# Attention scores from two-part queries and keys, 64 rows per head, two heads on opposite halves of the partitions

## The chip, the cores and the metric

The kernel runs on 1 core of one Trainium2 chip. The metric is the device time of one execution in microseconds (us). Engines are named as in the profile: TensorE (PE; its weight loads PEld), VectorE (DVE), ScalarE (ACT), GpSimd (POOL) and SyncE (SP), which here only issues DMAs.

## What is computed

One transformer-like block on x of shape [2, 2048, 256] (two sequences, called batches here), in float32:

```python
x = x + attention(layernorm(x), Wq, Wk, Wv)      # 16 heads of 16, causal, softmax
x = x + ternary_linear(layernorm(x), weight)
x = x + mixture(layernorm(x), ...)               # 8 experts, top 2, gated conv
x = x + ternary_linear(layernorm(x), weight)

scores = einsum('bhsd,bhtd->bhst', q, k) / sqrt(16)
scores = where(causal, scores, -inf)
out = einsum('bhst,bhtd->bhsd', softmax(scores), v)
```

## The kernel before, in words

**Projection** (`phase_project`). Eight steps of 512 tokens. In each, TensorE transposes the normalized tokens, projects queries and keys into four PSUM banks (L447, six matmuls of 512 columns each, on operands cut into a high and a low half of type fp32r), then the values (L458). A float32 query or key is then cut into three bfloat16 parts: ScalarE copies the first (L359), VectorE takes the rest (L408), ScalarE copies the second (L366), GpSimd takes the third (L382). SP stores the parts to DRAM (`qk_parts`, L336). GpSimd also computes the inverse roots of the normalization three steps ahead (`root_of`, L147 to L163), and VectorE applies them (L174). In the sixth step SP issues the twelve loads of the first group of batch 0 (`load_qk`, L226) between its stores.

**Attention** (`phase_attention`). Heads are taken in four groups of 4; one group of both batches is a *turn*: three turns are passes of a loop, the fourth is written out after it. The queries and keys of a group stand in `q[b]`, `k[b]`, 4 heads side by side, with 96 rows of split products (6 pairs of parts by 16), and 12 more rows with which the row maximum is subtracted within the matmul. Every engine follows one list written by `attention_order`; its steps are:

- `max`: for 128 queries and up to 512 keys, the scores of a pair of heads (L720, two matmuls of 96 rows into two PSUM banks), a mask added by a 128-row matmul where the block is diagonal (L723), then one VectorE reduction of both banks (L842). Two slots, so a step waits for the reduction two steps back.
- `negate`, `lift`, `place`: VectorE combines the maxima, GpSimd cuts them into three bfloat16 parts (`cut_max`, L668 to L671), TensorE transposes them (L731), VectorE copies them out of PSUM (L855) and into the extra rows of `q[b]` (L860). A block's maximum steps run 32 steps ahead of its scores.
- `score`: for 128 keys and up to 512 queries of one head, one matmul of 108 rows (L764), on the diagonal followed by a mask of 128 rows (L767); ScalarE takes the exponential (L818). Three banks, so a score waits for the exponential three scores back.
- `value`: the four heads' probabilities times values, four float32 matmuls side by side on 32 columns each (L782).

A *tile* is 128 keys by 512 queries of four heads: per tile 4 scores and one value group, with two or so maximum steps between. The list puts 2 scores and a maximum step, then the value group of the tile before, then the other 2 scores and the rest. A turn has 80 tiles (32 of them diagonal), 320 scores (128 masked), 160 maximum steps (64 masked), 8 lifts; the last turn has 128 maximum steps, because no group follows whose first 32 it would do.

Meanwhile SP and GpSimd prepare expert weights (`expand_piece`, L273 to L276, a piece every third tile), GpSimd copies values (L661), and SP, when a batch's last value of a turn is done, loads that batch's next group (L226, twelve DMAs of 256 KB). After attention come the feed-forward, the router, the experts and the second feed-forward, which the change does not touch.

## Time and profile before

| | |
|---|---|
| median of 3 runs | 2102.65 us (2101.76 to 2106.93) |
| the profiled execution | 2106.66 us, its span 2104.8 us |
| TensorE busy over the span | 1827.7 us (87%) |
| VectorE | 1180.5 us (56%) |
| GpSimd | 1067.2 us (51%) |
| ScalarE | 965.9 us (46%) |
| first projection matmul, first attention matmul, first score, last score | 21.86, 130.49, 170.4, 1151.7 us |

The span runs from the first to the last instruction that the profiler recorded; the 1.9 us around it are start and end. Shares of the span are averages over stages that have different limits: attention lies between 130 and 1152 us.

### The profile page before, as it was taken

The numbers are of one execution on the slowest core, as the hardware profiler recorded it, in microseconds if no ns is written. First come the engines' busy times: TensorE is split into PE (matmuls) and PEld (weight loads), VectorE is DVE, ScalarE is ACT, GpSimd is POOL, SyncE is SP. The second block draws the span as 40 slices with busy tenths as digits, with TensorE's granted clock in tenths as the row PEclk, the third lists the DMA queues.
The fourth block names the chain that finished last, engine by engine and source line by source line (L and its number), as shares of the span: only waits on it lengthen the run. The fifth ranks groups of instructions, "written<-read, shape, count | busy, mean of one in ns | idle before, by whom it ended". The sixth has DMA issues, their size and how long they took to land. (4 is left out here: it accounts for less than half of the span.)

```text
span 2104.8 us, 37364 instructions
## 1 busy us (share of the span) xinstructions
PE 1827.7 (87%) x11313; PEld 1116.9 (53%) x11313; DVE 1180.5 (56%) x1522; ACT 965.9 (46%) x1862; POOL 1067.2 (51%) x1632
## 2 busy tenths in 40 slices
PE   6858999879997899999998572699999999999965
PEld 5723333333332333333332552588888888888855
DVE  6658777667875778778783645233333333333325
ACT  4514665546665566665666530233333333333324
POOL 5524434343242533535435637566666666666625
PEclk9968999989998999999999765799999999999987
DMA  4495264452635526365322730225335563544323
GB/s 160 136 155 126 83 112 154 100 139 84 116 127 112 140 81 121 119 114 152 118 96 70 289 123 1 63 64 179 84 69 195 189 195 68 191 122 140 69 65 115
DMA packets 115235, 254.47 MB, mean 121 GB/s; under 512 B 16142, under 2 KB 63956, under 8 KB 110932
## 3 DMA queue, kind: packets, MB, share of 16 engines
q1 hardware_dynamic: 88924, 205.50, 35.0%
q0 software_dynamic: 26128, 46.59, 9.7%
q8 instruction: 108, 1.77, 0.4%
q14 instruction: 75, 0.61, 0.1%
HBM read 167.06 MB, written 84.97 MB: 120 GB/s over the span
## 5 line engine op out<-in xcount | busy, mean ns | idle before, releaser
L818 ACT ACTIVATE at_probs<-at_ps_s 128x512 f32<-128x512 f32 (+3 forms) x1280 | 597.8, 535 | 426.8 <-PE at_ps_s L767 222.4
L842 DVE TENSOR_REDUCE at_mx<-at_ps_m 128x2 f32<-128x1024 f32 (+3 forms) x640 | 658.1, 1061 | 199.2 <-PE at_ps_m L720 102.6
L720 PE MATMUL at_ps_m<-at_k,at_q 96*128 96x512 bf16 (+3 forms) x1280 | 369.7, 362 | 61.8 <-issue 20.6
L764 PE MATMUL at_ps_s<-at_q,at_k 108*128 108x512 bf16 (+3 forms) x1280 | 372.2, 358 | 35.8 <-issue 13.8
L1464 PE MATMUL mx_ps_x<-w_buf,mx_h_hi 128*128 x1136 | 363.0, 401 | 0.0
L1423 POOL DMA_INDIRECT mx_got<-xn_d,rows_g x284 | 272.3, 959 | 94.7 <-issue 86.2
L782 PE MATMUL at_ps_o<-at_probs,at_v 128*32 128x512 f32 (+3 forms) x2560 | 303.2, 546 | 5.0 <-ACT at_o_t L826 3.9
L764 PEld LDWEIGHTS at_ps_s<-at_q,at_k 108*128 108x128 bf16 x1280 | 108.6, 98 | 363.0 <-ACT at_probs L818 251.1
L1464 PEld LDWEIGHTS mx_ps_x<-w_buf,mx_h_hi 128*128 128x128 f32 x1136 | 208.3, 188 | 44.5
L1464 PE MATMUL mx_ps_x<-w_buf,mx_h_lo 128*128 x568 | 224.8, 396 | 0.0
L668 POOL TENSOR_TENSOR at_nm<-at_nm,at_zero 128x16 bf16<-128x16 f32 x32 | 7.1, 221 | 397.0 <-DVE at_nm L848 397.0
L720 PEld LDWEIGHTS at_ps_m<-at_k,at_q 96*128 96x128 bf16 x1280 | 115.4, 100 | 171.5 <-DVE at_mx L842 49.6
L1590 DVE TENSOR_TENSOR mx_a_lo<-mx_ps_a,mx_a_hi 128x512 fp32r<-128x512 f32 x71 | 49.1, 692 | 215.3 <-ACT mx_a_hi L1560 215.3
L1435 POOL DMA_INDIRECT res_d<-mx_y,rows_s x71 | 114.9, 1618 | 61.0 <-ACT mx_y L1538 25.4
L1546 ACT ACTIVATE mx_x_act<-mx_x_in 128x512 f32<-128x512 f32 x71 | 44.9, 632 | 218.3 <-DVE mx_x_in L1579 218.3
L1569 DVE TENSOR_TENSOR mx_h_lo<-mx_ps_h,mx_h_hi 128x1024 fp32r<-128x1024 f32 x71 | 86.9, 1224 | 92.8 <-ACT mx_h_hi L1531 92.8
L276 POOL TENSOR_TENSOR ex_out<-ex_piece,ex_out 128x512 fp32r<-128x512 f32 x96 | 124.5, 1297 | 7.5
L1560 ACT ACTIVATE mx_a_hi<-mx_ps_a 128x512 fp32r<-128x512 f32 x71 | 42.5, 598 | 186.0 <-PE mx_ps_a L1489 186.0
L1428 POOL DMA_INDIRECT mx_w_slot<-w_d,rows_w x71 | 66.9, 943 | 110.2 <-ACT mx_y L1538 108.3
L1464 PEld LDWEIGHTS mx_ps_x<-w_buf,mx_h_lo 128*128 128x128 f32 x568 | 107.0, 188 | 26.0
L1531 ACT ACTIVATE mx_h_hi<-mx_ps_h 128x1024 fp32r<-128x1024 f32 x71 | 72.9, 1026 | 96.7 <-PE mx_ps_h L1457 96.0
L1579 DVE TENSOR_TENSOR mx_x_in<-mx_ps_x,b_buf 128x512 f32<-128x512 f32 x71 | 49.1, 691 | 116.8 <-PE mx_ps_x L1464 116.8
(202 smaller groups left out, 2794.4 us busy)
## 6 DMA issues: line engine op xcount, KB each, us to landing
wexp<-ex_out SPq DMA_DIRECT2D x96, 512.0 KB, 2.9
w_buf<-wexp SPq DMA_DIRECT2D x32, 1536.0 KB, 14.6
ex_raw<-win_t SPq DMA_DIRECT2D x80, 256.0 KB, 4.6
ex_taps<-taps_t SPq DMA_DIRECT2D x64, 256.0 KB, 4.3
qk_parts<-pj_part SPq DMA_DIRECT2D x32, 384.0 KB, 2.7
at_q<-qk_parts SPq DMA_DIRECT2D x48, 256.0 KB, 8.9
at_k<-qk_parts SPq DMA_DIRECT2D x48, 256.0 KB, 18.4
mx_got<-xn_d,rows_g POOLq DMA_INDIRECT x284, 2.8
```

The lines of the kernel that those rows point to most:

```text
L276: pool.tensor_tensor(lo, prod, hi.bitcast(F32), ALU.subtract).then_inc(env["piece_done"], 1)
L720: ins = pe.matmul(ps_m[:, slot, i, 0:width], qb[b][0:QK_ROWS, h, rows:rows + P], kb[b][0:QK_ROWS, h, ch * 512:ch * 512 + width], start=Tru ...
L764: ins = pe.matmul(ps_s[:, s % S_BANKS, 0:width], kb[b][0:S_ROWS, h, u * P:(u + 1) * P], qb[b][0:S_ROWS, h, q0:q0 + width], start=True, sto ...
L782: ins = pe.matmul(ps_o[32 * h:32 * h + 32, j * P:512], vb[b][:, u, h, :], probs[:, v % 2, h, 0:512 - j * P], start=(u == 0), stop=(u == 4 ...
L818: act.activation(probs[:, unit % 2, h, 0:width], ps_s[:, s % S_BANKS, 0:width], ACT.Exp, scale=SCORE_SCALE).then_inc(exped, 1)
L842: dve.tensor_reduce(mx[:, q % 2, qt, 2 * pair:2 * pair + 2, ch], ps_m[:, slot, :, 0:width], AX.X, ALU.max).then_inc(slot_read, 1)
L1423: pool.indirect_dma_start(got[b % NG][:, i * EMB:(i + 1) * EMB], None, xn_d, bass.IndirectOffsetOnAxis(rows_g[:, b:b + 1], 0), element_off ...
L1428: pool.indirect_dma_start(w_slot[b % 4][:], None, w_d, bass.IndirectOffsetOnAxis(rows_w[:, b:b + 1], 0)).then_inc(w_got[b % 4], 16)
L1435: pool.indirect_dma_start(res_d, bass.IndirectOffsetOnAxis(rows_s[:, b:b + 1], 0), y[b % 2][:], None, compute_op=ALU.add).then_inc(y_added ...
L1464: ins = pe.matmul(out, a[:, h[0], h[1]], z, start=first and k == 0, stop=last and k == 2)
L1531: act.activation(h_hi[:, b % 2], ps_h[:], ACT.Copy).then_inc(h_high, 1)
L1569: dve.tensor_tensor(h_lo[:, b % 2], ps_h[:], h_hi[:, b % 2].bitcast(F32), ALU.subtract).then_inc(h_low, 1)
```

## The change

Queries and keys are cut into two fp32r parts instead of three bfloat16 parts, and the product is made of three pairs of parts instead of six. A head takes 64 partitions: 16 for the maximum rows (8 used; the others are zero) and 48 for the products. Heads with an even number stand on partitions 0 to 63, odd ones on 64 to 127. The two matmuls of a maximum step, and neighbouring scores, therefore read opposite halves of the partitions; in a maximum step both are now issued before the two masks. The masks stay bfloat16 matmuls of 128 rows. Second and third parts (L366, L382) go, VectorE writes the low half itself. All loads of queries and keys, and of the constant rows, move from SP's queue to GpSimd's: for group 0 of batch 0 in twelve pieces of 512 tokens behind the store of each of the first four projection steps, otherwise fourteen DMAs (`fetch_group`) when the batch's last value of a turn is done.

```diff
-SPLIT_Q = (0, 0, 0, 1, 1, 2)
-SPLIT_K = (0, 1, 2, 0, 1, 0)
+SPLIT_Q = (0, 0, 1)
+SPLIT_K = (0, 1, 0)
+PAIRS = GRP // 2
+HALF_P = P // 2
+MAX_ROWS = 2 * GRP
+LIFT_ROWS = HALF_P + MAX_ROWS
...
+def load_rows(eng, env, qk_parts, t, b, g, at, n):
+    buf, split = ((env["q"][b], SPLIT_Q), (env["k"][b], SPLIT_K))[t]
+    for odd in range(2):
+        for r, p in enumerate(split):
+            src = qk_parts[t, p, bass.ts(g, GRP * DH), bass.ds(at + b * SEQ, n)]\
+                .rearrange("(j a d) t -> a d j t", a=2, d=DH)[odd]
+            row = HALF_P * odd + DH * (r + 1)
+            eng.dma_start(buf[row:row + DH, :, bass.ds(at, n)], src).then_inc(env["qk_loaded"][b], 16)
+
+def clear_rows(eng, env, b, no_rows):
+    for odd in range(2):
+        eng.dma_start(env["q"][b][HALF_P * odd:HALF_P * odd + DH], no_rows.bitcast(F32R)).then_inc(env["qk_loaded"][b], 16)
...
 # projection, SP
-                    if left == SBLK // 2 - 2:
-                        for j in range(2):
-                            sp.wait_ge(stored[j], (i + 1) * 32 + 64)
-                        load_qk(sp, env, qk_parts, 0, 0)
 # projection, ACT
-                    for j in range(4):
-                        act.wait_ge(rest_done, i * 4 + j + 1 + 4)
-                        act.activation(part[:, p, j, 1], rest[:, j], ACT.Copy).then_inc(mid_done, 1)
 # projection, POOL: before the steps, and in each
+                clear_rows(pool, env, 0, no_rows)
+                hot_rows(pool, env, 0, max_rows)
                     if left > 2:
                         norm.root_of(pool, i + 3, 1 - p)
-                    for j in range(4):
-                        pool.wait_ge(mid_done, i * 4 + j + 1)
-                        pool.tensor_tensor(part[:, p, j, 2], rest[:, j], part[:, p, j, 1], ALU.subtract)\
-                            .then_inc(low_done, 1)
+                    if not isinstance(i, int):
+                        pool.wait_ge(stored[p], (i - p) * 32 + 128)
+                        pool.sem_inc(fetching, 1)
+                        for t in range(2):
+                            load_rows(pool, env, qk_parts, t, 0, 0, i * 512, 512)
 # projection, DVE
-                        dve.tensor_tensor(rest[:, j], ps_p[:, j], part[:, p, j, 0], ALU.subtract).then_inc(rest_done, 1)
+                        dve.tensor_tensor(part[:, p, j, 1], ps_p[:, j], part[:, p, j, 0].bitcast(F32), ALU.subtract)\
+                           .then_inc(low_done, 1)
 # attention, SP: in the loop
-                        sp.wait_ge(valued, item_end(b, g + 1))
-                        load_qk(sp, env, qk_parts, b, g + 1)
 # attention, POOL
+                def load_group(b, g):
+                    clear_rows(pool, env, b, no_rows)
+                    for t in range(2):
+                        load_rows(pool, env, qk_parts, t, b, g, 0, SEQ)
+                def fetch_group(b, g):
+                    pool.wait_ge(valued, item_end(b, g))
+                    pool.sem_inc(fetching, 1)
+                    load_group(b, g)
...
-                    link(pool.tensor_tensor(nm3[:, :, 0], nm[:], zero[:], ALU.add))
-                    link(pool.tensor_tensor(nm_r[:], nm[:], nm3[:, :, 0], ALU.subtract))
-                    link(pool.tensor_tensor(nm3[:, :, 1], nm_r[:], zero[:], ALU.add))
-                    pool.tensor_tensor(nm3[:, :, 2], nm_r[:], nm3[:, :, 1], ALU.subtract).then_inc(nm_ready, 1)
+                    pool.tensor_tensor(hi, twice, zero[:].rearrange("p t (a h) -> p t a h", a=2), ALU.add)\
+                        .then_inc(lift_chain, 1)
+                    pool.wait_ge(lift_chain, n + 1)
+                    pool.tensor_tensor(lo, twice, hi.bitcast(F32), ALU.subtract).then_inc(nm_ready, 1)
...
+                for j in range(2):
+                    pool.wait_ge(env["stored"][j], (SBLK // 2 + 1) * 64)
+                hot_rows(pool, env, 1, max_rows)
+                load_group(1, 0)
...
+                            if v == n_value // BATCH and order is loop_order:
+                                fetch_group(0, g + 1)
...
                 with pool.Fori(0, NGRP - 1) as g:
                     turn(g, loop_order)
+                    fetch_group(1, g + 1)
 # attention, PE: maximum step
-                        ins = pe.matmul(ps_m[:, slot, i, 0:width], qb[b][0:QK_ROWS, h, rows:rows + P],
-                                        kb[b][0:QK_ROWS, h, ch * 512:ch * 512 + width], start=True, stop=not diag)
-                        if diag:
+                        half = slice(HALF_P * i, HALF_P * (i + 1))
+                        ins = pe.matmul(ps_m[:, slot, i, 0:width], qb[b][half, pair, rows:rows + P],
+                                        kb[b][half, pair, ch * 512:ch * 512 + width], start=True, stop=not diag)
+                    if diag:
+                        for i in range(2):
                             ins = pe.matmul(ps_m[:, slot, i, width - P:width], identb[:], mask_q[:],
 # attention, PE: score; the rows_set wait before the turns goes
-                            ins = pe.matmul(ps_s[:, s % S_BANKS, 0:width], kb[b][0:S_ROWS, h, u * P:(u + 1) * P],
-                                            qb[b][0:S_ROWS, h, q0:q0 + width], start=True, stop=not diag)
+                            half = slice(HALF_P * (h % 2), HALF_P * (h % 2 + 1))
+                            ins = pe.matmul(ps_s[:, s % S_BANKS, 0:width], kb[b][half, h // 2, u * P:(u + 1) * P],
+                                            qb[b][half, h // 2, q0:q0 + width], start=True, stop=not diag)
 # attention, DVE: place
-                    dve.tensor_copy(qb[b][QK_ROWS:S_ROWS, :, q * 512:(q + 1) * 512],
-                                    lift_row[QK_ROWS:S_ROWS, :].unsqueeze(1).to_broadcast([MAX_ROWS, GRP, 512]))\
-                       .then_inc(placed, 1)
+                    for odd in range(2):
+                        rows = slice(HALF_P * odd, HALF_P * odd + MAX_ROWS)
+                        ins = dve.tensor_copy(qb[b][rows, :, q * 512:(q + 1) * 512],
+                                              lift_row[rows, :].bitcast(F32).unsqueeze(1).to_broadcast([MAX_ROWS, PAIRS, 512]))
+                    ins.then_inc(placed, 1)
```

## Rows read from the trace of the kernel before

**Rows 1.** Stretches of 25 us: busy time (instructions) by engine, granted clock, DMA share, GB/s.

```profile
275.00:300.00 25.00, 24.39 (x199) 10.72 (x198) 20.24 (x25) 15.55 (x39) 10.52 (x15) 1.00 0.52 90
...
400.00:425.00 25.00, 12.32 (x100) 5.66 (x96) 9.09 (x13) 7.75 (x19) 2.34 (x3) 0.77 0.77 125
```

**Rows 2.** Timeline, one unmasked tile: start us, us, engine, line, operation, tiles, count.

```profile
1024.83 1.06 PE L782 MATMUL at_ps_o<-at_probs,at_v 128*32 128x512 f32 x8
...
1026.27 0.60 PE L720 MATMUL at_ps_m<-at_k,at_q 96*128 96x512 bf16 x2
...
1026.70 0.60 PE L764 MATMUL at_ps_s<-at_q,at_k 108*128 108x512 bf16 x2
...
1027.36 0.22 PE L723 MATMUL at_ps_m<-sb_mask_q,sb_identb 128*128 128x128 bf16 x1
...
1027.41 0.38 PE L720 MATMUL at_ps_m<-at_k,at_q 96*128 96x512 bf16 x1
...
1027.63 0.22 PE L723 MATMUL at_ps_m<-sb_mask_q,sb_identb 128*128 128x128 bf16 x1
...
1027.78 1.06 PE L782 MATMUL at_ps_o<-at_probs,at_v 128*32 128x512 f32 x8
```

**Rows 3.** Timeline, a tile of the last turn, beside which no maximum step stands.

```profile
1125.37 1.06 PE L782 MATMUL at_ps_o<-at_probs,at_v 128*32 128x512 f32 x8
...
1126.79 2.06 ACT L818 ACTIVATE at_probs<-at_ps_s 128x512 f32<-128x512 f32 x4 [0.33 <-PE at_ps_s L764]
...
1127.76 1.07 PE L782 MATMUL at_ps_o<-at_probs,at_v 128*32 128x512 f32 x8
```

**Rows 4.** Groups by line, shapes apart, 200 to 1150 us: reductions and placing.

```profile
L842 DVE TENSOR_REDUCE at_mx<-at_ps_m 128x2 f32<-128x1024 f32 x415 | 495.1, 1221 | 102.2 <-PE at_ps_m L720 97.6
...
L860 DVE COPY at_q<-at_lift_row 12x2048 bf16<-12x2048 bf16 x29 | 27.5, 950 | 0.9
```

**Rows 5.** Timeline, projection: two fp32r matmuls of 512 columns.

```profile
97.86 0.39 PE L447 MATMUL pj_ps_p<-pj_xt_lo,pj_w_hi 128*128 128x512 f32 x1
...
98.09 0.39 PE L447 MATMUL pj_ps_p<-pj_xt_hi,pj_w_lo 128*128 128x512 f32 x1
```

**Rows 6.** The page, costliest groups: weight loads of fp32r and of bfloat16.

```profile
L1464 PEld LDWEIGHTS mx_ps_x<-w_buf,mx_h_hi 128*128 128x128 f32 x1136 | 208.3, 188 | 44.5
...
L720 PEld LDWEIGHTS at_ps_m<-at_k,at_q 96*128 96x128 bf16 x1280 | 115.4, 100 | 171.5 <-DVE at_mx L842 49.6
```

**Rows 7.** Timeline, the end of the projection on SP's queue and on TensorE.

```profile
113.55 16.34 SPq L336 DMA_DIRECT2D qk_parts<-pj_part  x4
...
130.49 0.27 PE L720 MATMUL at_ps_m<-at_k,at_q 96*128 96x128 bf16 x1 [19.23 <-PEq L312]
```

**Rows 8.** Timeline, one projection step on GpSimd and VectorE.

```profile
67.97 0.20 POOL L147 TENSOR_TENSOR sb_mean<-sb_stats 128x4 f32<-128x4 f32 x1 [3.87 <-DVE sb_stats L135]
...
72.49 4.68 POOL L382 TENSOR_TENSOR pj_part<-pj_rest,pj_part 128x512 bf16<-128x512 f32 x4
...
72.58 4.75 DVE L174 TENSOR_SCALAR sb_xn<-sb_res,sb_mean,sb_rstd 128x256 f32<-128x256 f32 x4 [3.50 <-POOL sb_shift L163]
```

**Rows 9.** Timeline, the same line of VectorE in the first step.

```profile
17.67 1.38 DVE L174 TENSOR_SCALAR sb_xn<-sb_res,sb_mean,sb_rstd 128x256 f32<-128x256 f32 x4 [2.26 <-POOL sb_shift L163]
```

**Rows 10.** The page, costliest groups: what GpSimd issues and computes.

```profile
L1423 POOL DMA_INDIRECT mx_got<-xn_d,rows_g x284 | 272.3, 959 | 94.7 <-issue 86.2
...
L1435 POOL DMA_INDIRECT res_d<-mx_y,rows_s x71 | 114.9, 1618 | 61.0 <-ACT mx_y L1538 25.4
...
L276 POOL TENSOR_TENSOR ex_out<-ex_piece,ex_out 128x512 fp32r<-128x512 f32 x96 | 124.5, 1297 | 7.5
```

**Rows 11.** Waits between 95 and 215 us: in total, times, longest.

```profile
PE at_ps_s L764 <- DMA at_k<-max_rows: 2.9, 1, 2.9
```

**Rows 12.** Timeline, TensorE after the first turn's end, and what it waited for.

```profile
417.08 0.61 PE L764 MATMUL at_ps_s<-at_q,at_k 108*128 108x512 bf16 x1 [6.83 <-issue]
...
430.36 1.04 PE L720 MATMUL at_ps_m<-at_k,at_q 96*128 96x512 bf16 x2 [10.33 <-issue]
```

More of the change, by code:

```diff
@@ L291, in phase_project @@
         res, v_all = env["res"], env["v_all"]
-        part = sb("part", [P, 2, 4, 3, 512], BF16)
+        part = sb("part", [P, 2, 4, 2, 512], F32R)
         w_raw = sb("w_raw", [P, 3, KC, EMB])
@@ L295, in phase_project @@
         w_lo = sb("w_lo", [P, 3, KC, EMB], F32R)
-        rest = sb("rest", [P, 4, 512])
         ps_p = ps("ps_p", [P, 6, 512])
@@ L304, in phase_project @@
         w_hi_done, w_lo_done = sem("w_hi"), sem("w_lo")
-        projected, first_done, rest_done, mid_done, low_done = (
-            sem("projected"), sem("first"), sem("rest"), sem("mid"), sem("low"))
+        projected, first_done, low_done, fetching = sem("projected"), sem("first"), sem("low"), sem("fetching")
         norm = Norm(env, "pj", 0)
@@ L335, in step @@
                         sp.wait_ge(low_done, i * 4 + j + 1 + 4)
[L336 to L341 removed]
+                        sp.dma_start(dst.rearrange("a p t -> p a t").bitcast(F32), part[:, p, j].bitcast(F32)).then_inc(stored[p], 16)
                 pipeline(sp, step)
@@ L388, in _ @@
             def _(dve):
[L389 removed]
+                dve.sem_inc(low_done, 4)
                 def ready(i):
@@ L598, in phase_attention @@
         v_copied = [sem(f"at_v_copied{b}") for b in range(BATCH)]
-        rows_set, v_ones = sem("at_rows_set"), sem("at_v_ones")
+        v_ones, fetching = sem("at_v_ones"), sem("at_fetching")
         scored, exped, valued = sem("at_scored"), sem("at_exped"), sem("at_valued")
@@ L603, in phase_attention @@
         o_copied, added, turn_chain = sem("at_o_copied"), sem("at_added"), sem("at_turn_chain")
-        QK_DMAS = 2 * len(SPLIT_Q)
-        slot_b = [ps_m[:, k, 0, 0:256].bitcast(BF16) for k in range(2)]
         def tiles_through(b, q):
@@ L618, in _ @@
             def _(sp):
-                for j in range(2):
-                    sp.wait_ge(env["stored"][j], (SBLK // 2 + 1) * 64)
-                load_qk(sp, env, qk_parts, 1, 0)
-                for b in range(BATCH):
-                    sp.dma_start(kb[b][QK_ROWS:S_ROWS], max_rows).then_inc(rows_set, 16)
                 for job in range(2):
@@ L713, in max_step @@
                     if (qt, pair, ch) == (0, 0, 0) and q == 0:
-                        pe.wait_ge(qk_loaded[b], (g + 1 + ahead) * QK_DMAS * 16)
+                        pe.wait_ge(qk_loaded[b], ((g + ahead) * (Q_DMAS + K_DMAS) + FIRST_DMAS[b]) * 16)
                     diag = ch == q
@@ L1593, in transformer @@
 def transformer(nc, x, wq_t, wk_t, wv_t, win_t, taps_t, conv_b, wout_t, w1_t, w2_t, wf_t,
-                identity, identity_b, mask_q, mask_k, max_rows, ones, upper, out):
-    qk_parts = nc.dram_tensor("qk_parts", [2, 3, EMB, TOK], BF16, kind="Internal").ap()
+                identity, identity_b, mask_q, mask_k, max_rows, no_rows, ones, upper, out):
+    qk_parts = nc.dram_tensor("qk_parts", [2, 2, EMB, TOK], F32R, kind="Internal").ap()
     with ExitStack() as ctx:
@@ L1668 @@
     above = np.triu(np.ones((P, P), np.float32), 1)
-    rows = np.zeros((3, GRP, GRP, SEQ), np.float32)
+    rows = np.zeros((2, 2, 2, GRP, PAIRS, SEQ), np.float32)
     for h in range(GRP):
-        rows[:, h, h] = 1.0
+        rows[h % 2, 0, :, h, h // 2] = 1.0
     arrays = {
@@ L1678 @@
         "mask_q": (NEG * above).astype(bf16), "mask_k": (NEG * above.T).astype(bf16),
-        "max_rows": rows.reshape(MAX_ROWS, GRP, SEQ).astype(bf16), "ones": np.ones((P, P), np.float32),
+        "max_rows": rows.reshape(2, DH, PAIRS, SEQ), "no_rows": np.zeros((DH, PAIRS, SEQ), np.float32), "ones": np.ones((P, P), np.float32),
         "upper": above,
```

57 lines of the change are left out of this document (25 added, 32 removed).

## The prediction

> **What bounds the kernel now.** I read the table of stretches first, then the timeline of single tiles, then the groups by line. In the attention stage TensorE is busy 24.4 of 25 us at a granted clock of 1.00, its 2.4 GHz level, with VectorE at 20.2 and ScalarE at 15.6 [rows 1]. The exception is the stretch just behind a turn's end, where it falls to 12.3 of 25 [rows 1].
>
> The timeline shows what fills TensorE [rows 2]. From value group to value group a tile of full width takes 2.95 us. The value group holds TensorE 1.0 us; its eight float32 matmuls (two passes for each of four heads) lie inside 1.06 us, so column groups do run side by side. Then come four pairs of 512 columns, about 0.43 us a pair (1026.27 to 1026.70), so 0.22 a matmul, one after another; a mask adds 0.06 (1027.36 to 1027.41). The sum, 1.0 + 8 x 0.22 + 2 x 0.06 and a gap of 0.09 ahead of the next value group, is the tile. That gap is a price worth seeing: a mask of 128 columns followed by another 128-wide matmul passes in 0.05 to 0.06, the same mask followed by the 32-column value group in 0.15 (1027.63 to 1027.78). Changing the shape of the array in use costs about 0.09.
>
> What would end last if TensorE had less to do? In the last turn, where no maximum steps stand, a tile still takes 2.39 us [rows 3]: value group, two scores, two exponentials of about 0.51, and the next value group waits for them. That chain is a floor of 2.4. VectorE's reduction takes 1.22 for a full step [rows 4], so two a tile give 2.44 and three 3.66. The stage can thus gain at most half a microsecond in a common tile.
>
> **Part 1: two matmuls at once.** A fp32r matmul of 512 columns takes 0.23 [rows 5] against 0.22. If two on opposite halves overlap as the value matmuls do, a pair costs 0.24 instead of 0.43. The trace shows no matmul on half the rows, so the gain lies between nothing (rather 0.02 lost a matmul) and 0.2 a pair; I take the overlap, by the value group, the nearest row. The unmasked tile falls to 1.09 + 2 x 0.24 + 2 x 0.24 = 2.05, with masks and their shape changes 2.36: below the floor. It becomes 2.40 to 2.45. A turn has 48 such tiles. Some 28 of them hold two steps and nothing else; by the sum above they take 2.83 without masks and 2.95 with, and gain about 0.4 each, 11 us; those with three steps, a turn or a placing are VectorE's already and gain nothing. VectorE's placing (0.95 before, 2048 bfloat16 values on 12 partitions) becomes two copies of 1024 float32 values, and the copy out of PSUM is wider; between 0 and 2 us more per lift, I take 0.9, which shows at half of the 8 lifts: 3 to 4 us. Together -8 us a turn.
>
> **Part 2: masks between them.** The masks still use all 128 rows. In a score the order stays matmul, mask, matmul, mask, so the 128 masked scores of a turn find no partner, and each goes from half the rows to all and back. Counted along the list that every engine follows, TensorE's shape changes 525 times a turn, before 176 times (in and out of value groups and lifts): 349 more. No row has a price for a change between row halves and the full array. The bounds are 0 and 0.15 (the row's 0.09, and as much again of fp32r's longer weight load, 188 ns against 100 [rows 6], as can show behind a change); I take the 0.09 of the column case [rows 2]. About 60 of the 349 fall in unmasked tiles, under the floor; 290 x 0.09 = +26 us stand in the 32 masked tiles, where TensorE has the longest sum: for one of full width 1.09 + 4 x (0.22 + 0.06) + 4 x 0.22 = 3.1. There the paired maximum steps give back about 1.75 x 0.17 x 32 = 9.5. Net +16.5, and for the turn +8.5; the four turns make +34 us.
>
> The Trainium skill, page TensorEngine Tiling (Array Packing), section Tiling Modes, says that changing the tiling mode, not merely the tile, drains TensorE; it counts 64 rows and 128 rows as different modes. The trace agrees for columns (0.09), and shows nothing for rows. By that rule the sum is the one above; without it, it would be the first rival.
>
> **Part 3: the projection.** GpSimd's third part (4.68 us a step) and the second copy go, and with them a collision: VectorE's normalization takes 4.75 us when it runs beside that work [rows 8] and 1.38 without [rows 9]. TensorE alone needs 24 x 0.23 + 24 x 0.115 (values have half the columns) = 8.3 us and the transposes. But in the first four steps GpSimd now issues twelve DMAs between two root computations (4.5 us, 67.97 to 72.49 [rows 8]). The trace has GpSimd issue only indirect DMAs, 0.96 to 1.62 us each [rows 10]. A plain one might cost much less, down to the 0.2 of GpSimd's short operations [rows 8]. I take 1.0: a DMA of few rows is nearer the gather. Then GpSimd needs 16.5 us a step. The first stores land near 33 us (estimate: first matmul at 21.9, a step of 8.3 and some 3 us of transfer), four rounds end near 99, and only then can the last block be normalized; the rest of that step and two more bring the stage's end near 121, where it was 111.3 (130.49 - 19.23 [rows 7]): +10.
>
> **Part 4: the start of attention.** TensorE then stood 19.2 us, until SP had got rid of four stores, 16.3 us for issues behind the twelve loads in its own queue [rows 7]. With the loads gone from SP, about 3 us of block change remain. Start: +10 - 16 = -6. The wait for the constant rows ahead of the first scores (2.9 us [rows 11]) goes too. Sum -9, taken as -10 with GpSimd's shorter `cut_max` (two operations for four).
>
> **Part 5: fetching in the turns.** Fourteen issues, 14 us, stand on GpSimd right behind a batch's last value. Queued behind them are two pieces of expert weights (six operations of 1.3 [rows 10], with value copies 9 us) and then a `cut_max`, which TensorE's lift waits for; it falls due 7 tiles later, near 20 us, and the lift a tile after that. 14 + 9 = 23 just fits: 0, dear if an issue is longer. SP, freed, waits for nothing that matters. Behind a turn's end TensorE stood 6.8 and 10.3 us without a wait that the profile shows [rows 12], while the loads are under way. The loads stay at that moment with about the same bytes (3 MB and 0.5 for zeros): no change, plus or minus 10 for each of two.
>
> **Sum**: 2106.7 + 34 - 10 = 2131 against the profiled execution; the median is 4.0 lower, so 2127.
>
> **The rivals.**
> - *Row halves change freely.* If a change between halves and the full array costs nothing, masked tiles gain 2 us a turn (VectorE and the floor then take over), unmasked 8: -40 in all, -10 at the start, 2053. For it: unlike the column case, every column and PSUM partition stays in use. Against it: the 0.09 is the same into and out of each value group. It turns at 0.06 a change, where the turn breaks even. Chance 0.27.
> - *Half price* (0.045): 290 x 0.045 - 9.5 = +3.5, so -4.5 a turn, -18, and the start: 2075 to 2100. Chance 0.13.
> - *No overlap.* Halves run one after another: an unmasked tile takes 8 x 0.23 + 1.09 = 2.95, +6 a turn; all 349 changes count, +31, and slower matmuls +3: +160, about 2253. Chance 0.10. For it: no row shows halves side by side.
> - *GpSimd too slow.* At 1.62 us an issue the projection takes 4 x 12 x 0.62 = 30 longer, and 22.7 + 9 = 32 us of work stand ahead of a `cut_max` due at 20 to 23: 9 us at each of six fetches, 54. About 2211. Chance 0.08.
>
> The Trainium skill, page TensorE: Matmul & The Clock Gate, section Packing small matmuls, has tiles in different row groups run at once, starting some 4 ns apart; no run here shows that yet.
>
> **How the numbers follow.** The forecast has 0.42, its own range 2105 to 2160 (a change at 0.07 to 0.12, an issue at 0.7 to 1.2). This kernel's measurement tells about 0.3%, 6 us, from no change. Faster: 0.27 of the first rival, 0.09 of half price and 0.03 of the forecast, 0.39. Same: 0.04 and 0.05 of these two, 0.09. Slower: the rest, 0.52. The range must reach both sides: from 2045, which holds the first rival, to 2205, which leaves out no overlap and most of the slow GpSimd.
>
> **What would show it.** Right: matmuls of a maximum step starting within 0.02 us of each other; unmasked tiles at 2.4 to 2.5; a mask starting 0.31 behind its matmul of 512 columns instead of 0.22, and masked tiles of full width at 3.3 or more; the first attention matmul near 124; TensorE still about 17 us idle behind the first two turns. Wrong: masks that follow without a gap, matmuls of a pair 0.23 apart, or a lift that waits for GpSimd's DMAs.

## The result and the profile after

| | before | after |
|---|---|---|
| median | 2102.48 us (4 executions, 2101.76 to 2106.93) | 2324.64 us (4 executions, 2311.71 to 2353.45) |
| first projection matmul, first attention matmul | 21.9, 130.5 | 22.9, 115.8 |
| first score, last score | 170.4, 1151.7 | 151.8, 1401.7 |
| last score to the end of the span | 953.1 | 950.2 |
| granted clock between first and last score | 0.96 | 0.81 |

The changed kernel is slower: the ratio is 1.103, 95% interval 1.098 to 1.109. The profiled execution (2353.45 us, span 2351.9) is the longest of the four and is left out of that ratio. Against the profiled execution of before it is 246.8 us longer. The table says where: the start gives 18.6 back, the end 2.9, and the stretch from the first to the last score takes 1250 us instead of 981, which is 269 more.

The four executions run the same instructions, and yet they differ by 42 us, in the order of their mean granted clock: 2311.7 us at 0.874, 2319.6 at 0.870, 2329.7 at 0.865, 2353.5 at 0.855.

The table of stretches shows that clock (columns as in [rows 1]).

```profile
152.00:1402.00 1250.00, 1169.51 (x6280) 479.68 (x6278) 768.01 (x843) 635.80 (x1310) 451.04 (x602) 0.81 0.42 95
...
289.70:301.70 12.00, 12.00 (x75) 5.45 (x75) 7.15 (x9) 5.50 (x13) 2.19 (x2) 1.00 0.34 89
...
300.00:325.00 25.00, 25.00 (x104) 10.76 (x103) 11.63 (x13) 8.04 (x19) 15.16 (x23) 0.53 0.79 86
...
1235.80:1270.00 34.20, 33.57 (x152) 14.64 (x150) 17.46 (x20) 13.15 (x29) 1.27 (x1) 0.60 0.10 33
...
1349.20:1400.70 51.50, 49.43 (x160) 14.54 (x159) 8.99 (x12) 24.30 (x49) 22.94 (x53) 0.50 0.14 52
```

Between 289.7 and 301.7 us TensorE runs at 2.4 GHz. Between 300 and 325, in a run of eight diagonal tiles (the last four of one batch, the first four of the next), the clock is almost all the time at 1.2 GHz, although TensorE counts as busy throughout. No wait led to it: in the 12 us before it fell, at 301.7, TensorE counted as busy without a gap. The same happens at this place in all four turns (the row from 1235.8 is the fourth). In the last 51.5 us of attention the clock stays down. Before the change it stood at 1.00 in most such stretches [rows 1]; behind a turn's end it was down for 20 to 24 us, and for 3.4 us at the ends of some blocks.

The timeline of a diagonal tile, at 2.4 GHz (start us, us, engine, line, operation, tiles, count):

```profile
293.75 1.07 PE L802 MATMUL at_ps_o<-at_probs,at_v 128*32 128x512 f32 x8
...
294.74 0.18 PEld L784 LDWEIGHTS at_ps_s<-at_q,at_k 64*128 64x128 f32 x1 [0.84 <-ACT at_probs L838]
294.74 0.44 PE L784 MATMUL at_ps_s<-at_q,at_k 64*128 64x384 f32 x1
295.11 0.10 PEld L787 LDWEIGHTS at_ps_s<-sb_mask_k,sb_identb 128*128 128x128 bf16 x1 [0.19 <-issue]
295.11 0.23 PE L787 MATMUL at_ps_s<-sb_mask_k,sb_identb 128*128 128x128 bf16 x1
...
295.27 0.44 PE L784 MATMUL at_ps_s<-at_q,at_k 64*128 64x384 f32 x1
...
295.80 0.51 PE L739 MATMUL at_ps_m<-at_k,at_q 64*128 64x512 f32 x2
295.91 0.19 PEld L784 LDWEIGHTS at_ps_s<-at_q,at_k 64*128 64x128 f32 x1
296.14 0.28 PE L784 MATMUL at_ps_s<-at_q,at_k 64*128 64x256 f32 x1
...
297.41 0.53 PE L802 MATMUL at_ps_o<-at_probs,at_v 128*32 128x384 f32 x4
```

The same tile before the change:

```profile
282.26 1.06 PE L782 MATMUL at_ps_o<-at_probs,at_v 128*32 128x512 f32 x8
283.26 0.34 PE L764 MATMUL at_ps_s<-at_q,at_k 108*128 108x384 bf16 x1
283.43 0.22 PE L767 MATMUL at_ps_s<-sb_mask_k,sb_identb 128*128 128x128 bf16 x1
283.49 0.33 PE L764 MATMUL at_ps_s<-at_q,at_k 108*128 108x384 bf16 x1
...
285.01 0.53 PE L782 MATMUL at_ps_o<-at_probs,at_v 128*32 128x384 f32 x4
```

From a score of 384 columns to its mask 0.37 us pass, from the mask to the next score 0.16: 0.53 for a masked score. Before the change these steps took 0.17 and 0.06. Two things seem to be in the 0.30 more. Each change of shape costs 0.10. And behind a change the weight load begins together with its matmul (both at 294.74), while without one it begins ahead of it (295.91 for the matmul at 296.14); so the first half-row matmul behind a change takes a further 0.10. This share is read off the start times; no run has it alone. The two matmuls of the maximum step, on the other hand, do overlap: one row, count 2, and what follows starts 0.34 later, not 0.43. The tile took 3.66 us; before, 2.75.

A diagonal tile a little later, at 1.2 GHz:

```profile
318.39 1.51 PE L802 MATMUL at_ps_o<-at_probs,at_v 128*32 128x384 f32 x8
...
323.91 0.65 PE L802 MATMUL at_ps_o<-at_probs,at_v 128*32 128x256 f32 x4
```

It takes 5.52 us. Before the change the same tile took 2.73. In all four turns this tile ran at 1.2 GHz.

An unmasked tile at 2.4 GHz, to be laid beside [rows 2]:

```profile
220.03 1.07 PE L802 MATMUL at_ps_o<-at_probs,at_v 128*32 128x512 f32 x8
...
221.03 0.50 PE L784 MATMUL at_ps_s<-at_q,at_k 64*128 64x512 f32 x2
...
221.56 1.57 ACT L838 ACTIVATE at_probs<-at_ps_s 128x512 f32<-128x512 f32 x3 [0.76 <-PE at_ps_s L784]
...
222.21 0.18 PEld L784 LDWEIGHTS at_ps_s<-at_q,at_k 64*128 64x128 f32 x1 [0.18 <-ACT at_probs L838]
...
222.30 0.65 PE L739 MATMUL at_ps_m<-at_k,at_q 64*128 64x512 f32 x2
...
222.88 0.16 PEld L802 LDWEIGHTS at_ps_o<-at_probs,at_v 128*32 128x32 f32 x8 [0.37 <-ACT at_probs L838]
```

The first two scores start together. Yet the tile still takes 2.85 us: the second score of the next tile (its weights at 222.21) waits for an exponential to free its bank, the maximum step stands in the queue behind it, and the value group behind that. TensorE has less to do and waits instead.

The start, the end of the first turn, and VectorE's groups between 200 and 1400 us:

```profile
41.40 3.65 POOL L232 DMA_DIRECT2D at_q<-qk_parts  x6 [7.02 <-DMA qk_parts<-pj_part]
45.17 3.56 POOL L232 DMA_DIRECT2D at_k<-qk_parts  x6
...
115.78 0.33 PE L739 MATMUL at_ps_m<-at_k,at_q 64*128 64x128 f32 x2 [2.49 <-PEq L328]
...
457.61 0.78 PE L784 MATMUL at_ps_s<-at_q,at_k 64*128 64x512 f32 x1 [3.89 <-issue]
471.12 0.80 PE L739 MATMUL at_ps_m<-at_k,at_q 64*128 64x512 f32 x2 [8.85 <-issue]
```

```profile
L862 DVE TENSOR_REDUCE at_mx<-at_ps_m 128x2 f32<-128x1024 f32 x414 | 500.2, 1223 | 191.0 <-PE at_ps_m L739 179.6 <-PE at_ps_m L743 9.7
L882 DVE CAST at_q<-at_lift_row 8x1024 fp32r<-8x1024 f32 x58 | 59.5, 1026 | 0.4
```

Twelve issues take GpSimd 7.2 us, and TensorE waits 2.5 us at the block change where it waited 19.2 [rows 7]. Behind the first turn it stands 3.9 and 8.9 us where it stood 6.8 and 10.3 [rows 12]. VectorE's reductions are as long as before [rows 4]; it now waits 191 us for TensorE ahead of the full ones.

### The profile page after: what moved, and what is told of

Read it like the earlier page. It is cut to its first block and busy times, and to the rows that moved or that the text cites. A ratio compares the mean times of both kernels' runs of the same rounds, so it can differ in the third digit from the quotient of the medians.

```text
span 2351.9 us, 37307 instructions
## 1 busy us (share of the span) xinstructions
PE 2089.4 (89%) x11313; PEld 1255.1 (53%) x11313; DVE 1210.5 (51%) x1554; ACT 976.3 (42%) x1830; POOL 1100.3 (47%) x1689
## 5 line engine op out<-in xcount | busy, mean ns | idle before, releaser
L838 ACT ACTIVATE at_probs<-at_ps_s 128x512 f32<-128x512 f32 (+3 forms) x1280 | 623.6, 536 | 649.9 <-PE at_ps_s L787 364.7
L862 DVE TENSOR_REDUCE at_mx<-at_ps_m 128x2 f32<-128x1024 f32 (+3 forms) x640 | 668.8, 1063 | 319.1 <-PE at_ps_m L739 190.3
L784 PE MATMUL at_ps_s<-at_q,at_k 64*128 64x512 f32 (+3 forms) x1280 | 498.6, 509 | 41.4 <-ACT at_probs L838 19.3
L784 PEld LDWEIGHTS at_ps_s<-at_q,at_k 64*128 64x128 f32 x1280 | 218.5, 213 | 412.0 <-ACT at_probs L838 232.5
L739 PE MATMUL at_ps_m<-at_k,at_q 64*128 64x512 f32 (+3 forms) x1280 | 337.6, 488 | 44.5 <-issue 17.4
L802 PE MATMUL at_ps_o<-at_probs,at_v 128*32 128x512 f32 (+3 forms) x2560 | 356.0, 634 | 1.3 <-ACT at_o_t L846 0.8
L680 POOL TENSOR_TENSOR at_nm<-at_nm,at_zero 128x32 fp32r<-128x32 f32 x32 | 7.9, 246 | 616.7 <-DVE at_nm L868 616.7
L739 PEld LDWEIGHTS at_ps_m<-at_k,at_q 64*128 64x128 f32 x1280 | 144.0, 213 | 105.4 <-DVE at_mx L862 35.7
L787 PE MATMUL at_ps_s<-sb_mask_k,sb_identb 128*128 128x128 bf16 x512 | 127.2, 248 | 0.0
```

What stands on the lines that cost most here:

```text
L739: ins = pe.matmul(ps_m[:, slot, i, 0:width], qb[b][half, pair, rows:rows + P], kb[b][half, pair, ch * 512:ch * 512 + width], start=True, s ...
L784: ins = pe.matmul(ps_s[:, s % S_BANKS, 0:width], kb[b][half, h // 2, u * P:(u + 1) * P], qb[b][half, h // 2, q0:q0 + width], start=True, s ...
L787: ins = pe.matmul(ps_s[:, s % S_BANKS, 0:P], identb[:], mask_k[:], start=False, stop=True)
L802: ins = pe.matmul(ps_o[32 * h:32 * h + 32, j * P:512], vb[b][:, u, h, :], probs[:, v % 2, h, 0:512 - j * P], start=(u == 0), stop=(u == 4 ...
L838: act.activation(probs[:, unit % 2, h, 0:width], ps_s[:, s % S_BANKS, 0:width], ACT.Exp, scale=SCORE_SCALE).then_inc(exped, 1)
L862: dve.tensor_reduce(mx[:, q % 2, qt, 2 * pair:2 * pair + 2, ch], ps_m[:, slot, :, 0:width], AX.X, ALU.max).then_inc(slot_read, 1)
```

## The experiments

**First four: are the shape changes the cause, or the half rows?** Two kernels leave the masks out, one from the changed kernel and one, as its control, from the kernel before.

```diff
-                    if diag:
-                        for i in range(2):
-                            ins = pe.matmul(ps_m[:, slot, i, width - P:width], identb[:], mask_q[:], ...
...
-                            if diag:
-                                ins = pe.matmul(ps_s[:, s % S_BANKS, 0:P], identb[:], mask_k[:], ...
```

Changed kernel without masks:

> Leaves out: both causal masks (the 128 mask matmuls of the scores and those of the maximum steps), so that later keys count too. In the changed kernel nothing but value groups, lifts and turns then changes the array's shape. Theory A (changes between row halves and the full array cost 0.10 us each, and the pauses that they leave bring the granted clock down): the clock goes back to 1.00 in attention, the first score stays at 152 and the last falls from 1402 to 1100-1150; 2035 to 2085 us. Theory B (64-row matmuls bring the clock down by themselves, whatever stands between them): the clock stays at 0.7 to 0.9 in attention and the time at 2200 or more. Theory C (GpSimd's fetches hold the turns up): the stretches behind the fetches stay as long as they are, 2150 to 2250, clock near 1.0 elsewhere.

Kernel before without masks:

> Leaves out: both causal masks, in the kernel before. It is the control for the changed kernel without masks. All theories: 256 masks fewer a turn at 0.06 us, part of it hidden under VectorE and the exponentials: 30 to 60 us less, 2040 to 2075 us, clock 1.00. The difference between this and the changed kernel without masks is what row halves are worth when nothing stands between them: theory A has the changed one 10 to 40 us faster, theory B over 130 us slower.

The other two use only the 64 rows of one half for every mask: once in the changed kernel, where this takes the shape changes away, once in the kernel before, where it brings them in.

```diff
-                                ins = pe.matmul(ps_s[:, s % S_BANKS, 0:P], identb[:], mask_k[:], ...
+                                ins = pe.matmul(ps_s[:, s % S_BANKS, 0:P], identb[half], mask_k[half], ...
```

Changed kernel with half-row masks:

> Leaves out: half of each mask. Every mask of the changed kernel is a matmul over the 64 rows of the half on which its head lies, instead of all 128, so the number of instructions is the same and only the shape changes around the masks are gone. Theory A: as without masks plus some 0.06 a mask: 2050 to 2100 us, clock near 1.00. Theory B: 2200 or more, clock 0.7 to 0.9. Theory C: 2150 to 2250.

Kernel before with half-row masks:

> Leaves out: half of each mask. In the kernel before, every mask becomes a matmul over 64 rows, so that the shape changes come in and the full-row scores stay: some 512 changes a turn more (into and out of each of 256 masks). Theory A: 40 to 50 us a turn at 0.10 a change where TensorE is the bound, and the clock falls: 2250 to 2400 us. Theory B: the clock stays at 1.00, and the drain alone gives 2200 to 2280. If changes between half and full rows cost nothing: 2102.

| kernel | median us | ratio to before (2102.7; the last row's own 2102.5), interval | first to last score us | clock there |
|---|---|---|---|---|
| before | 2102.7 | | 981 | 0.96 |
| before, no masks | 2070.6 | 0.985 (0.982 to 0.988) | 946 | 0.96 |
| before, half-row masks | 2284.1 | 1.087 (1.084 to 1.089) | 1161 | 0.94 |
| changed, no masks | 2101.4 | 0.999 (0.997 to 1.001) | 1017 | 0.87 |
| changed, half-row masks | 2137.8 | 1.017 (1.012 to 1.022) | 1029 | 0.91 |
| changed | 2324.6 | 1.103 (1.098 to 1.109) | 1250 | 0.81 |

Shape changes alone, put into the kernel before, cost 181 us; taken out of the changed kernel they give 187 back. So the masks that force them are the main cause, and theory A holds in that, though 2138 us lies above the 2050 to 2100 that it gave for half-row masks (and below theory B's 2200). The 2284 us of the kernel before with half-row masks lie in its range too, just above theory B's, though the clock fell only to 0.94. The timeline of the kernel before with half-row masks shows the price at full clock, in the same tile as above:

```profile
308.94 1.06 PE L784 MATMUL at_ps_o<-at_probs,at_v 128*32 128x512 f32 x8
309.94 0.34 PE L765 MATMUL at_ps_s<-at_q,at_k 108*128 108x384 bf16 x1
310.21 0.23 PE L769 MATMUL at_ps_s<-sb_mask_k,sb_identb 64*128 64x128 bf16 x1
310.37 0.34 PE L765 MATMUL at_ps_s<-at_q,at_k 108*128 108x384 bf16 x1
```

0.27 and 0.16 where it was 0.17 and 0.06: 0.10 a change, into half rows and out of them. For 512 changes a turn that is 205 us in all, of which 181 came out.

But theory A is not the whole. It had the changed kernel without masks 10 to 40 us ahead of its control, at a clock of 1.00. It is 31 us behind, at 0.87 (its profiled execution is the longest of ten, 13 us above their median). Nothing stands between its half-row matmuls, and still the clock falls behind the ends of turns and blocks, and once it does not come back at all. The last turn from its 67th tile on, where no masks of maximum steps and no fetch stand, as stretches: first the changed kernel without masks, then with half-row masks, then the kernel before with half-row masks.

```profile
1117.10:1164.10 47.00, 43.57 (x145) 11.79 (x144) 9.03 (x12) 23.36 (x49) 22.67 (x53) 0.50 0.16 57
```

```profile
1147.40:1178.10 30.70, 25.69 (x161) 8.85 (x161) 9.01 (x12) 23.48 (x50) 23.18 (x53) 1.00 0.24 87
```

```profile
1303.10:1332.30 29.20, 27.14 (x161) 7.13 (x160) 9.87 (x15) 23.72 (x50) 24.50 (x61) 1.00 0.26 90
```

The first two have the same unmasked tiles there, instruction for instruction; one runs them at 1.2 GHz and takes 4.07 us a tile, the other at 2.4 GHz and takes 2.60. The kernels with full-row scores have 1.00 there (the kernel before: 28.1 us; without masks: 27.7). So theory B is right in part: half-row scores do not bring the clock down in steady work, but once a wait has let it fall it comes back late, and here not at all. (The half-row scores are also fp32r, the full-row ones bfloat16; no run tells the two apart.) Theory C fell: with the masks' shape changes gone, no stretch behind a fetch stays as long as in the changed kernel.

And the two causes act together. This is the run of eight diagonal tiles in the fourth turn, first in the kernel before with half-row masks, then in the changed kernel with half-row masks:

```profile
1210.50:1234.80 24.30, 23.92 (x151) 9.34 (x150) 17.81 (x20) 12.75 (x30) 1.96 (x2) 1.00 0.16 59
```

```profile
1055.80:1075.30 19.50, 17.67 (x156) 8.75 (x156) 16.90 (x20) 12.39 (x30) 3.56 (x3) 1.00 0.28 91
```

Shape changes among full-row scores leave the clock at 1.00 here, and so do half-row scores without shape changes. In the changed kernel, which has both, it falls (0.60 and 34.2 us, the row from 1235.8 above); in each of the three kernels the four turns agree.

**The second four: the tile that did not get shorter, the clock, the queue, and half the changes.** In the kernel with half-row masks the maximum step goes ahead of the next tile's second score:

```diff
-        order += [("score", b, q, u, h) for h in range(before)] + mine[:cut]
+        order += [("score", b, q, u, 0)] + mine[:cut] + [("score", b, q, u, h) for h in range(1, before)]
```

> Leaves out: half of each mask, as the kernel with half-row masks, to which it is compared. One line of the order is changed: the maximum step that stands behind the first two scores of the next tile goes between them. Theory D (the unmasked tile of 2.83 is a chain: value group, score, one exponential that frees a bank, the second score of the next tile, the maximum step queued behind it, value group): the tile falls to 2.55-2.70 although no work is removed; some 110 such tiles give 15 to 30 us, so 2110 to 2125 us. Theory E (VectorE's reductions, or TensorE's own sum, make the 2.83): the tile stays at 2.83 and the time at 2130 to 2145.

The median is 2112.4 us (ratio 1.005, 1.002 to 1.008), 25 less than with half-row masks. The tile:

```profile
198.16 1.06 PE L803 MATMUL at_ps_o<-at_probs,at_v 128*32 128x512 f32 x8
199.15 0.50 PE L785 MATMUL at_ps_s<-at_q,at_k 64*128 64x512 f32 x2
...
199.72 0.70 PE L739 MATMUL at_ps_m<-at_k,at_q 64*128 64x512 f32 x2
...
200.34 0.50 PE L785 MATMUL at_ps_s<-at_q,at_k 64*128 64x512 f32 x1
200.82 0.64 PE L803 MATMUL at_ps_o<-at_probs,at_v 128*32 128x512 f32 x4
```

2.66 us instead of 2.84, with the same work. Theory D holds: the maximum step was late because it stood behind a score that waited for its bank. Of the 25 us about 20 are the order's: at the 67th tile of the last turn this kernel is 19.7 us ahead (1127.7 against 1147.4). From there on the two kernels have the same instructions, and yet this one runs them at 1.2 GHz where the other had 30.7 us at 1.00:

```profile
1127.70:1175.70 48.00, 45.41 (x164) 13.84 (x163) 9.04 (x12) 23.46 (x49) 22.75 (x53) 0.50 0.16 55
```

So whether the clock comes back in this stretch can differ from one execution to the next. The executions of both kernels lie in groups 15 to 20 us apart (2108 to 2121 and 2129 to 2135 us here, 2127 to 2130 and 2145 with half-row masks), about what the stretch is worth; that it makes the groups is not shown.

In the changed kernel, the last turn's unmasked scores are multiplied twice:

```diff
+                            for _ in range(1 if diag or order is loop_order else 2):
                                 ins = pe.matmul(ps_s[:, s % S_BANKS, 0:width], kb[b][half, h // 2, ...
```

> Compared to the changed kernel. In the last turn alone every unmasked score is multiplied twice into the same bank; nothing else is changed. Theory F (at 1.2 GHz in the last turn TensorE has too little to do on half its rows for the clock to rise again; more matmuls bring it back): granted clock near 1.00 behind tile 66 of the last turn, tiles of 2.6 to 2.8 instead of 4.07, the last half turn 120 to 140 us instead of 157, and the time 10 to 30 us less. Theory G (work as such costs time): tiles of 4.5 to 5.0, the last half turn 165 to 175.

```profile
1339.40:1376.10 36.70, 34.90 (x196) 14.13 (x196) 9.07 (x12) 23.91 (x49) 22.29 (x52) 0.98 0.20 72
```

With more to multiply, the same tiles take 3.07 us instead of 4.07, the stretch 36.7 us instead of 51.5, its clock is 0.98 instead of 0.50, and the last half turn takes 137 us instead of 157. This stretch alone proves little, since with half-row masks it stood at 1.00 once without doubling. The run of eight diagonal tiles says more: in the first three turns of this execution, without doubling, it takes 34.1 to 35.3 us at 0.56 to 0.60, as in all four turns of the changed kernel; in the fourth, behind doubled scores, it does not fall:

```profile
1234.80:1259.10 24.30, 23.90 (x162) 11.91 (x160) 17.33 (x20) 12.64 (x29) 0.79 (x1) 1.00 0.14 44
```

Theory F holds for the clock, and theory G, with its tiles of 4.5 to 5.0, does not. The whole time did not follow: the profiled execution is 16 us shorter than that of the changed kernel, but the median is 2341.6 us (ratio 1.114, 1.109 to 1.119), not 10 to 30 us less. Ahead of that stretch, doubled scores beside maximum steps lengthen some 13 tiles by 0.46; the remainder lies within the scatter of this kernel's executions and is left open.

In the kernel before, the loads of queries and keys go to GpSimd's queue and nothing else is changed:

```diff
-                        load_qk(sp, env, qk_parts, 0, 0)
...
+                    if left == SBLK // 2 - 2:
+                        for j in range(2):
+                            pool.wait_ge(stored[j], SBLK // 4 * 64 + 64)
+                        load_qk(pool, env, qk_parts, 0, 0)
```

> The kernel before, with its own bfloat16 rows, masks and shapes; all loads of queries and keys go from SP's queue to GpSimd's, at the places where the changed kernel has them. If the fetch's queue alone makes the earlier start and costs nothing in the turns: first attention matmul at 114 to 118 instead of 130.5, and 2083 to 2092 us. If GpSimd's issues hold up the turns: half turns of 125 or more instead of 118, and 2110 to 2150. If GpSimd, busy with third parts, issues too late: 2098 to 2105.

The median is 2094.4 us, ratio 0.994 (0.992 to 0.996): less than both kernels, but in none of the three ranges, and the first attention matmul came at 129.6, not 114 to 118.

```profile
129.61 0.27 PE L724 MATMUL at_ps_m<-at_k,at_q 96*128 96x128 bf16 x1 [17.93 <-PEq L312]
```

```profile
L312 POOLq DRAIN  x1: 15367/15367/15367, 113.8 to 113.8; - x1
```

```profile
113.46 15.55 SPq L336 DMA_DIRECT2D qk_parts<-pj_part  x4
```

All engines leave the projection together. GpSimd's drain (its wait at the end of the block) took 15.4 us, until 129.2, with its loads under way. And SP's last four stores took 15.6 us, until 129.0, though no load stood in SP's queue any more; before it was 16.3 [rows 7], and in the changed kernel, whose loads are over by then, each of the four takes 0.37. So the loads hold up the end by being under way at that time, in whichever queue they are issued. What is left as the reason why the changed kernel starts earlier is that it loads each 512 tokens as they are stored; no run has that alone. Half turns took 117 to 120 us (106 in the last) and 137 at the turn boundaries, where it was 117 to 119 (106) and 141: GpSimd's issues lengthen a half turn by 2.6 us at most, and the gain sits at the start and at the boundaries.

In the changed kernel, the masked scores of two heads go in pairs: both matmuls, then both masks.

```diff
+                            pair = diag and h % 2 == 0 and order[n + 1:n + 2] == [("score", b, q, u, h + 1)]
...
+                            for i in range(1 + pair):
...
                                 ins = pe.matmul(ps_s[:, t % S_BANKS, 0:width], kb[b][half, h // 2, ...
+                            for i in range(1 + pair):
+                                if diag:
+                                    ins = pe.matmul(ps_s[:, (s + i) % S_BANKS, 0:P], identb[:], mask_k[:], ...
```

> Compared to the changed kernel. A masked score of an even head is multiplied together with that of the next head, and then both are masked: 128 shape changes a turn fewer, and no work less. Theory A, drain alone: 128 x 4 x 0.10 = 51 us less, 2265 to 2285 us. Theory A with the clock (part of the half-speed stretches goes with the changes): 2200 to 2260. If the wait of the second score for its bank holds back the first one's mask: 2300 to 2340.

The median is 2198.3 us, ratio 1.043 (1.039 to 1.047): 126 less than the changed kernel, where the expectation had 51 for the changes alone. A pair at 2.4 GHz:

```profile
284.71 0.44 PE L789 MATMUL at_ps_s<-at_q,at_k 64*128 64x384 f32 x2
285.08 0.28 PE L793 MATMUL at_ps_s<-sb_mask_k,sb_identb 128*128 128x128 bf16 x2
285.30 0.50 PE L739 MATMUL at_ps_m<-at_k,at_q 64*128 64x512 f32 x2
```

Two masked scores with their masks take 0.59 us where they took 1.06, because the pair's matmuls also overlap. For 64 pairs and four turns that is 120 us where nothing else covers it. From the first to the last score:

```profile
152.00:1245.00 1093.00, 993.11 (x6281) 401.35 (x6277) 760.76 (x843) 614.03 (x1310) 452.14 (x603) 0.91 0.48 108
```

The clock rose from 0.81 to 0.91 with it, and the diagonal tile that had 5.52 us at 1.2 GHz now takes 2.86 at 2.4 GHz. The run of eight diagonal tiles no longer falls in any turn: 21 us at 1.00, where the changed kernel takes 34.2 to 35.2. How much of the 126 us is the pair's own and how much the clock's, this run does not tell apart.

**The last two: versions that could beat both.** The kernel before with its first fetch a projection step earlier:

> The kernel before with its loads on GpSimd's queue, as in the run with that queue alone, but the first twelve issues stand one projection step earlier, behind the fifth step's third parts instead of the sixth's. If the start was held by the transfer of the first queries and keys, which GpSimd has to see landed before the block of the projection ends: first attention matmul at 116 to 122 instead of 129.6, and 2082 to 2090 us against 2094. If the 7 us of issues delay the third parts of the steps behind them: the projection ends later by as much, and the time is 2092 to 2100.

Its median is 2096.7 us, ratio 0.996 (0.994 to 0.998), the same as the step before. The first attention matmul came at 134.3. What waited now was another transfer:

```profile
124.01 2.07 ACT L354 ACTIVATE pj_part<-pj_ps_p 128x512 bf16<-128x512 f32 x4 [17.58 <-DMA qk_parts<-pj_part]
```

ScalarE waited 17.6 us for the stores out of the buffer that it writes next; they were under way at the same time as the loads. The time is in the second range, but not for its reason, the issues. Moving the loads only moved the wait.

And the changed kernel with everything that the runs pointed to. Each mask is the product of two constants of 64 rows, so it needs only the rows of its own half:

```diff
-                                ins = pe.matmul(ps_s[:, s % S_BANKS, 0:P], identb[:], mask_k[:], ...
+                                ins = pe.matmul(ps_s[:, s % S_BANKS, 0:P], mask_k[half], mask_q[half], ...
...
+    fac_k = np.concatenate([same * np.exp(step * at) * tiny ** 0.5, same * 1.0])
+    fac_q = np.concatenate([-(same * np.exp(-step * at)) * tiny ** 0.5, -wall * earlier])
```

> The changed kernel with everything that the runs pointed to: masks as a product of two 64-row factors (two constants take the place of the identity and the two masks), so that a mask is one matmul on the half of its head and nothing changes shape; the maximum step between the next tile's first two scores where two plain steps stand; and, in the last turn, the first five unmasked tiles of the last block with doubled scores, so that the clock comes back. From the kernel with half-row masks (2138): the order gives back 25, the last turn 0 to 15: 2095 to 2115 us. It beats the kernel before (2103 to 2106) only if the clock stays up in more of the short stretches behind turns than it did with half-row masks; then 2070 to 2090.

The median is 2122.6 us, ratio 1.010 (1.006 to 1.014): 202 of the 222 us are won back, but it lies above the 2095 to 2115 expected and is still behind the kernel before. From first to last score it takes 1020 us at a clock of 0.92. The last turn's stretch is at 1.00 (31.4 us), but the short falls behind turns and blocks are still there.

## Why the prediction was wrong

The sign was right, at a chance of 0.52, and the mechanism of part 2 too; the size was missed by 198 us, outside the range. By its own steps:

- **Part 1, overlap: right. Its gain: wrong.** In 510 of the 640 maximum steps the two matmuls start within 10 ns of each other, mostly 3 or 4 ns apart. (The Trainium skill, page TensorE: Matmul & The Clock Gate, section Packing small matmuls, says some 4 ns; the trace agrees for these steps.) But the step from there to tiles of 2.40 to 2.45 failed: they took 2.83 to 2.85, and 3.05 with masks in a maximum step. The floor was read in the last turn, where no maximum steps stand [rows 3]; with them in the queue another chain ends last, value group, score, exponential, freed bank, second score, maximum step, value group. The floor itself rose too: 2.60 in the last turn at 2.4 GHz instead of 2.39, which fits the two shape changes between which the value group stands. In place of -8 a turn there was nothing.
- **Placing: near.** A copy takes 1.03 us on average, 2.05 for the two, against 0.95 before [rows 4]: 1.1 a lift, 0.9 was taken.
- **Part 2, the change of shape: the mechanism right, the price too low, the cover not there.** 0.09 was taken and 0.10 measured; but each masked score pays three times, not twice, 0.30 instead of 0.18, by the start times because the weight load behind a change stands in the open. For 128 scores and four turns that is 154 us where nothing else covers it, against 92. That is the bound of 0.15 a change which the prediction named and did not take. (The Trainium skill, page TensorEngine Tiling (Array Packing), section Tiling Modes, has a change of mode drain TensorE. The trace agrees, with 0.10 us each way.) With 0.15, and no gain in unmasked tiles, the prediction's own sum gives 290 x 0.15 - 9.5 = 34 a turn, 136 in all, and with the start some 2220 us, an estimate. The other 105 us to the median are in none of its terms.
- **The clock: not in the prediction at all, and about half of the loss.** It took 1.00 from [rows 1] and left it there. If every tile that ran below full clock is set against the same tile at full clock (of another turn, or where none had it, of the kernel before with half-row masks or of the last turn with doubled scores), 130 to 155 of the 269 us are lost that way, an estimate that depends on the tiles taken to compare; in the kernel before it is some 6, with half-row masks 32, with pairs 50. What is left, 115 to 140, is the price of the shape changes less what the overlap gave. This is the longest of the four executions; at the median, 29 us shorter, it would be 100 to 125 of 222, if the executions differ by the clock alone.
- **Part 3, the projection: wrong by 8, in the kernel's favour.** A plain DMA issue on GpSimd takes 0.5 us, with what stands between them 7.2 for twelve, not 1.0 each, and the projection's last matmul came at 112.9 instead of 110.9 us. The first issue stood at 41.4 us, when the stores had landed, not near 33.
- **Part 4, the start: the size right, the reason wrong.** It came to -14.7 at the first matmul and -18.6 at the first score where -10 was taken, the difference being part 3's. But SP's stores were not late because they stood behind the loads in one queue: with the loads on GpSimd's queue the same four stores took 15.6 us instead of 16.3. As far as the runs show, the wait went because the change also has the loads done earlier.
- **Part 5, the fetches: right.** One lift waits for GpSimd, 0.6 us; the idle stretches behind the first two turns came to 12.7 and 14.0 us instead of 17.

Of the rivals, the two that end faster needed cheaper changes, and no overlap and a slow GpSimd were both refuted. The right answer was a rival that was not there: changes at 0.15 with the clock falling. What stays open is what exactly lets the clock fall. The runs show that it falls behind waits in every kernel; that with full-row scores it comes back soon even among shape changes (0.94); that with half-row scores it comes back late (0.87 to 0.91), and with both later still (0.81); that with both it also falls without a wait, in the run of diagonal tiles; and that it stayed up there where the half-row work ahead was doubled. Whether the half rows do it or their type, fp32r, is open, and what the chip counts is not shown. That activity releases the slower level is also what the Trainium skill says (page TensorE: Matmul & The Clock Gate, section The HAM clock gate); the run with doubled scores agrees, with 1.00 against 0.60 in that run of tiles, but the stretch at 0.50 counted as busy too, 49.4 of 51.5 us.

A fetch on SP's queue within the changed kernel was not tried.

## What to carry to other kernels

Count the shape changes of TensorE before splitting its rows, and price each by what it uncovers: here 0.10 us for the change and, by the start times, as much again for a weight load that no longer runs ahead. Work saved on an engine shortens a tile only if the chain behind it does not stand in the same queue; a floor has to be read where the same instructions stand in line. And when the work in TensorE's array is halved, ask what happens to its clock after the next wait and among shape changes: at 1.2 GHz the saving is gone.

## What the runs showed of the hardware

- The same unmasked tiles ran at 1.2 GHz with 4.07 us and at 2.4 GHz with 2.60, stretches of 47.0 and 30.7 us, without a difference in their instructions; TensorE counted as busy 43.6 of 47.0 us and the clock stayed down.
- In the run of eight diagonal tiles the clock fell with TensorE counted as busy for all of the 12 us before. It did so only where half-row fp32r scores and shape changes came together (0.56 to 0.60); with either alone, or with masked scores in pairs, it stayed at 1.00.
- With the scores ahead done twice, that run stayed at 1.00 and took 24.3 us instead of 34.2; the last stretch took 36.7 us instead of 51.5.
- A change between 64 and 128 rows costs 0.10 us in each direction with bfloat16 operands (0.27 for 0.17, 0.16 for 0.06). With fp32r scores the change from a mask to a score costs the same, and a masked score 0.30 more in all.
- GpSimd's drain at the end of a block took 15.4 us while its loads were under way, and SP's four stores beside them 15.6 us, with no load in SP's queue.
- VectorE's placing copy takes 0.67 us alone and up to 1.67 at times when GpSimd works on expert weights; those operations of GpSimd grow as well, from 1.3 to 1.7 us.
